# Two-layer graph network on one core: order of the first loads and checks, and SyncE's row numbers without range checks

## The chip, the cores and the metric

The kernel runs on one core of a Trainium2 chip. The metric is the device time of one execution in microseconds (us); lower is better. The core's engines run their own instruction streams: PE (TensorE), DVE (VectorE), ACT (ScalarE), POOL (GpSimd) and SP (SyncE), and meet at semaphores. Sixteen DMA engines move data for all of them.

## The reference

12500 nodes of 128 floats, 400000 edges sorted by their target. Both layers normalize the node rows (layer norm, then relu), gather the source row of each edge, and sum the edges' messages into the target nodes.

```python
edge_index = jnp.stack([src, dst])
h = jnp.maximum(_layernorm(x, axis=-1), 0.0)
x = x + _L0_gnn_ref(h, edge_index, edge_weight, L0_gnn_W, L0_gnn_b)
h = jnp.maximum(_layernorm(x, axis=-1), 0.0)
x = x + _L1_gnn_ref(h, edge_attr_4, edge_attr_8, L1_gnn_W_up_s, ..., edge_index)
```

In layer 0 a message is the edge's weight times the row, and the sum goes through a 128x128 matrix and a bias. In layer 1 the rows first go through an "up" product, an edge's message is a product of its row, four edge attributes and the output of a small network (8 to 64 to 64 to 128) of its eight features, and the sums go through an output product.

## The kernel before, in words

**Start.** x (98 blocks of 128 nodes) comes into SBUF in four parts and a tail (L298, L301; `X_PARTS`: tiles 0-1, 2-5, 6-9 and 10-13 of seven blocks each), all issued by SP before anything else. ACT issues the loads that the checks of the edge order need: the first target of each of 128 stretches (L486), the first and the last target of each of 625 work items, single numbers that lie far apart (L489, L490, the "bounds"), the whole of dst (L492), and a weight matrix (L493). SP then issues the first edge lists (L315), 43 small weight loads (L321), and, as each of the 14 tiles is normalized, its store into the node table in DRAM (L325).

VectorE makes the statistics of a tile (`row_stats`, L703 to L710) and its scales (`row_scales`, L716 and L718), and ScalarE the square root and the normalization (`norm`, L503). Between the tiles VectorE finds out whether the edges allow the quick path of one pass. `vote_bounds` takes the bounds (L724 to L727), waits until TensorE has turned them into columns (L1020 to L1024), and compares how far the targets of an item spread (L729 to L740); `compare` and `vote_order` see whether dst is sorted (L745, L752), `judge` sums the votes. Here one pass is enough.

**Layers.** Edges are handled in items of five tiles of 128 edges (640 edges, with targets in a window of 64 nodes): five items make a body, five bodies a macro-tile, 25 macro-tiles a layer. POOL gathers the source rows of each tile with one indirect DMA (L464), 124 or 125 a macro-tile, into a ring of five items. It waits until the picks (node numbers) of an item are there and the rows that stood in its place have been used. TensorE sums the messages with one-hot matrices, in layer 1 after the products on ScalarE and VectorE (the last of them is L939).

**SyncE in the layers.** `store_body` runs once a body: it stores two finished blocks and (layer 1) loads two blocks of x1 for the output sum (L345, L350; VectorE uses them at L889). The macro-tile's first body loads the edge lists of the next. The other four fetch the rows of one edge tile of the next macro-tile, which POOL thus needn't gather: `far_rows` reads eight node numbers from SBUF into registers (L355) and issues eight one-row DMAs (L359). It is called four times a body, 16 times a macro-tile and 384 times a layer (24 macro-tiles). TensorE, ScalarE and VectorE wait for these rows at the fifth item of a macro-tile, POOL does not.

The order of the work is the order in which the program is written; each engine goes through its stream, and nothing is moved by a planner. The read of the numbers:

```python
loads, nodes = nc.values_load_multi_w_load_instructions(
    raw_ends[G * BODY - 1:G * BODY, 0, r:r + FAR_GATHERED // 2], [mybir.EngineType.SP],
    min_val=0, max_val=N - 1)
for i, node in enumerate(nodes):
    sp.dma_start(rows[r + i:r + i + 1, SLOTS, :], L.table[ds(node, 1), :]).then_inc(L.far_in, 16)
```

Of the kernel before, what the change touches and what calls it, by code (L numbers as in the profile page):

```python
# [25 lines left out]
def build_gnn(nc, x, src, dst, ea4, ea8, ew, W0, b, Wus, Wuv, A1, b1, A2, b2, A3, Wos, Wov, out):  # L26
# [11 lines left out]
    N, E = x.shape[0], src.shape[0]  # L38
# [29 lines left out]
    with ExitStack() as ctx:  # L68
# [3 lines left out]
        def sem(name):  # L72
            return ctx.enter_context(nc.semaphore(name))
# [94 lines left out]
        order_in = sem("order_in")  # L168
        bounds_in = sem("bounds_in")
        bounds_f_set = sem("bounds_f_set")  # L170
        bounds_turned = sem("bounds_turned")
        fallen = sem("fallen")
        w_t_in = sem("w_t_in")
# [119 lines left out]
        def _(sp):  # L293
            rows_of = lambda table, t: table[ds(t * GW, GW), :].rearrange("(b p) d -> p b d", p=P)
            cut = lambda ap: ap.rearrange("p (b d) -> p b d", d=P)
            for i, (a, z) in enumerate(X_PARTS):
                to = min(z * GB, NB - 1)
                sp.dma_start(cut(arena[:, a * GW:to * P]),  # L298
                             x[a * GW:to * P, :].rearrange("(b p) d -> p b d", p=P)).then_inc(x_in[i], 16)
# [52 lines left out]
            def far_rows(L, m, at):  # L352

                for r in range(at, at + FAR_GATHERED // 2, FAR_GATHERED // 2):
                    loads, nodes = nc.values_load_multi_w_load_instructions(  # L355
                        raw_ends[G * BODY - 1:G * BODY, 0, r:r + FAR_GATHERED // 2], [mybir.EngineType.SP],
                        min_val=0, max_val=N - 1)
                    for i, node in enumerate(nodes):
                        sp.dma_start(rows[r + i:r + i + 1, SLOTS, :], L.table[ds(node, 1), :]).then_inc(L.far_in, 16)  # L359

# [121 lines left out]
        def _(act):  # L482
            def copy(to, of, **k):
# [5 lines left out]
            act.dma_start(raw_bounds[:, 0, :], bounds[:, :, 0], allow_slow_non_contiguous=True).then_inc(bounds_in, 16)  # L489
            act.dma_start(raw_bounds[:, 1, :], bounds[:, :, G * P - 1],  # L490
                          allow_slow_non_contiguous=True).then_inc(bounds_in, 16)
            act.dma_start(d1, dst.rearrange("(r c) -> r c", r=P)).then_inc(order_in, 16)  # L492
            act.dma_start(w_t[:, :], W0).then_inc(w_t_in, 16)  # L493

# [185 lines left out]
        def _(dve):  # L680
# [3 lines left out]
            def link(ins):  # L684

                links[0] += 1
                ins.then_inc(chain, 1)
                dve.wait_ge(chain, links[0])
# [11 lines left out]
            def row_stats(t, count, lo):  # L700

                for g in range(GB):
                    last = v.bn_stats(stats[:, lo + g, :], arena[:, ds(t * GW + g * P, P)])  # L703
                last.then_inc(stats_done, 1)
                after(dve, dve_turn, stats_done, 2 * count + 1)
                for g in range(GB):
                    last = v.bn_aggr(moments[:, lo + g, :], stats[:, lo + g, :])
                last.then_inc(stats_done, 1)
                dve.wait_ge(stats_done, 2 * count + 2)
                v.tensor_scalar(spread[:, lo:lo + GB], moments[:, lo:lo + GB, 1], EPS, None, ALU.add  # L710
                                ).then_inc(var_ready, 1)

            def row_scales(count, lo):

                dve.wait_ge(sd_ready, count + 1)
                v.reciprocal(scales[:, 0, lo:lo + GB], deviations[:, lo:lo + GB]).then_inc(inv_ready, 1)  # L716
                dve.wait_ge(inv_ready, count + 1)
                v.scalar_tensor_tensor(out=scales[:, 1, lo:lo + GB], in0=moments[:, lo:lo + GB, 0], scalar=-1.0,  # L718
                                       in1=scales[:, 0, lo:lo + GB], op0=ALU.mult, op1=ALU.mult).then_inc(ln_ready, 1)

            def vote_bounds():

                dve.wait_ge(bounds_in, 32)
                v.tensor_scalar(base_f[:, 1:NIT + 1], raw_bounds[:, 0, :], float(CAP), None, ALU.min)  # L724
                v.tensor_copy(last_nodes, raw_bounds[:, 1, :]).then_inc(bounds_f_set, 1)
                dve.wait_ge(bounds_f_set, 1)
                v.tensor_scalar(ends[:, 0:1], base_f[:, 1:2], float(P - W), None, ALU.subtract)  # L727
                dve.wait_ge(bounds_turned, 1)
                link(v.tensor_copy(bounds_f, bank[1][0:NBODY, 0:2 * BODY + 3]))  # L729
                v.tensor_tensor(spans[:, 0:BODY], bounds_f[:, BODY + 3:2 * BODY + 3], bounds_f[:, 0:BODY],  # L730
                                ALU.subtract)
                v.scalar_tensor_tensor(out=spans[:, BODY:2 * BODY], in0=bounds_f[:, 1:BODY + 1], scalar=-1.0,
                                       in1=bounds_f[:, 0:BODY], op0=ALU.add, op1=ALU.subtract)
                v.scalar_tensor_tensor(out=spans[:, 2 * BODY:3 * BODY], in0=bounds_f[:, 3:BODY + 3],
                                       scalar=float(W - P), in1=bounds_f[:, 0:BODY], op0=ALU.add, op1=ALU.subtract)
                link(v.tensor_scalar(ends[:, 1:2], base_f[:, NIT:NIT + 1], -1.0,
                                     float((LAST + 1) * P + W - 1), ALU.mult, ALU.add))
                v.tensor_reduce(small[0:NBODY, 2:3], spans, axis=AX.X, op=ALU.max)
                link(v.tensor_reduce(small[0:1, 3:4], ends, axis=AX.X, op=ALU.max))
                link(v.tensor_scalar(small[0:NBODY, 2:4], small[0:NBODY, 2:4], W - 0.5, None, ALU.is_gt))  # L740

            def compare():

                dve.wait_ge(order_in, 32)
                v.tensor_tensor(falls, d1[:, 0:C1 - 1], d1[:, 1:C1], ALU.subtract).then_inc(fallen, 1)  # L745
                link(v.tensor_tensor(small[0:P - 1, 1:2], d1[0:P - 1, C1 - 1:C1], small_i[0:P - 1, 1:2], ALU.is_gt))

            def vote_order():

                dve.wait_ge(consts, 3)  # L750
                dve.wait_ge(fallen, 1)
                link(v.tensor_reduce(small[:, 0:1], falls, axis=AX.X, op=ALU.max))  # L752
                link(v.tensor_scalar(small[:, 0:1], small[:, 0:1], 0.5, None, ALU.is_gt))
                dve.sem_inc(votes, 1)

            def judge():

                dve.wait_ge(counted, 1)

                link(v.tensor_reduce(flag[:, 1:2], bank[0][:, 0:4], axis=AX.X, op=ALU.add))  # L760
                link(v.tensor_scalar(flag[:, 0:1], flag[:, 1:2], 1.0, None, ALU.min))
                link(v.tensor_scalar(flag[:, 1:2], flag[:, 0:1], -1.0, 1.0, ALU.mult, ALU.add))
                link(v.tensor_scalar(base_f[:, :], base_f[:, :], flag[0:1, 1:2], None, ALU.mult))
                link(v.tensor_scalar(flag[:, 2:3], flag[:, 0:1], float(PASSES - 1), 1.0, ALU.mult, ALU.add))
                v.tensor_copy(small_i[:, 0:1], flag[:, 2:3]).then_inc(passes_ready, 1)

            vote_bounds()
            for i, (a, z) in enumerate(X_PARTS):
                dve.wait_ge(x_in[i], 16 if z < NBG else 32)
                for t in range(a, z):  # L770
                    row_stats(t, t, GB * t)
                    if t:
                        row_scales(t - 1, GB * (t - 1))
                    if t == 1:
                        compare()
                    if t == 4:
                        vote_order()
                    if t == 6:
                        judge()
# [463 lines left out]
```

## Time and profile before

| what | value |
|---|---|
| time, median of 3 runs | 7877.71 us (7875.16 to 7878.12) |
| the profiled execution's own time | 7873.27 us |
| its span | 7871.5 us |
| POOL busy | 5876.0 us (75%) |
| PE busy | 5683.4 us (72%) |
| DVE busy | 3993.9 us (51%) |
| ACT busy | 3229.7 us (41%) |
| mean granted TensorE clock | 0.972 |

The page's shares are means over three stretches: the start up to the first gather, layer 0, and layer 1 from about 4000 us on. SP has no busy time in it: its instructions are register work and DMA issues, and they are seen as "SPq" in timelines and in the chain. "issue" is time for which the profile shows no wait. In layer 0 POOL has long stretches in the chain, in layer 1 PE, ACT, DVE and SPq take turns with it, so that a share of the whole says little: what an engine waits for in its own stretch has to be read.

### The profile page before, as it was taken

What the parts mean: (1) busy time and instruction counts of PE and PEld (TensorE: products, weight loads), DVE (VectorE), ACT (ScalarE), POOL (GpSimd) and SP (SyncE); (2) the same over time, 40 slices, a digit from 0 to 9 for tenths busy, and PEclk for the clock granted to TensorE, in tenths of its full rate; (3) what the DMA queues carried; (4) which work ended last, traced back from release to release, by engine and by line L of the source; (5) the groups of instructions that cost most, each with busy time, mean ns of one, the idle gap of its engine ahead of it and who ended that gap; (6) DMA issues with size and microseconds to landing.
All of it is one profiled execution on the core that took longest, in us unless ns stands there. A gap on an engine that the chain in (4) does not pass through costs nothing.

```text
span 7871.5 us, 194968 instructions
## 1 busy us (share of the span) xinstructions
PE 5683.4 (72%) x29983; PEld 4913.7 (62%) x29983; DVE 3993.9 (51%) x13894; ACT 3229.7 (41%) x10347; POOL 5876.0 (75%) x6217
## 2 busy tenths in 40 slices
PE   3555555555555555555589899889999988998899
PEld 2444444444444444444477778778877877877787
DVE  5333333333333333333356667666666766666666
ACT  2111111111111111111157677667767776777677
POOL 4777777777777777777777777777777777777777
PEclk9999999999999999999999999999999999999999
DMA  4222222222222222222222222222222222222222
GB/s 109 63 63 63 63 63 64 63 63 63 64 63 62 64 63 62 63 64 63 63 68 68 72 68 68 71 69 68 68 73 67 68 67 73 68 66 71 70 67 70
DMA packets 461950, 528.76 MB, mean 67 GB/s; under 512 B 189579, under 2 KB 355749, under 8 KB 461100
## 3 DMA queue, kind: packets, MB, share of 16 engines
q0 software_dynamic: 199120, 407.74, 19.9%
q1 hardware_dynamic: 260432, 113.36, 5.3%
q14 instruction: 714, 5.85, 0.2%
q10 hardware_dynamic: 1676, 1.67, 0.1%
q8 instruction: 8, 0.13, 0.0%
HBM read 466.38 MB, written 55.88 MB: 66 GB/s over the span
## 4 chain that ended last, share of the span: by engine, by line
POOL 33%; issue 29%; PE 15%; SPq 14%; ACT 3%; DMA 2%; POOLq 1%; DVE 1%; ACTq 1%; DVEq 0%
POOL rows L464 33%; SPq L359 6%; PE bank L1169 5%; SPq L355 5%; PE bank L1084 3%; PE bank L1067 2%; PE bank L1073 2%; ACT arena L484 2%; SPq L366 2%; PE bank L1047 1%; POOLq L258 1%; PE bank L1059 1%; DMA rows<-up_table,picks 1%; SPq L350 1%; ACTq L484 1%
## 5 line engine op out<-in xcount | busy, mean ns | idle before, releaser
L464 POOL DMA_INDIRECT rows<-h_table,picks x3101 | 2931.9, 945 | 1023.0 <-issue 1019.6
L464 POOL DMA_INDIRECT rows<-up_table,picks x3101 | 2926.5, 944 | 958.3 <-issue 909.9
L1157 PE MATMUL bank<-hot,rows 128*128 128x64 f32 x6250 | 1441.7, 419 | 946.7 <-DMA rows<-h_table,picks 946.7
L1157 PEld LDWEIGHTS bank<-hot,rows 128*128 128x128 f32 x6250 | 1382.7, 330 | 1007.1 <-issue 763.1
L1169 PEld LDWEIGHTS bank<-hot,scratch 128*128 128x128 f32 x12500 | 1654.0, 201 | 300.9 <-DVE scratch L939 160.4
L484 ACT ACTIVATE arena<-rows,arena 128x128 f32<-128x128 f32 x6250 | 1783.0, 363 | 36.6 <-issue 13.9
L1169 PE MATMUL bank<-hot,scratch 128*128 128x64 f32 x12500 | 1632.6, 280 | 100.8 <-DVE scratch L939 100.5
L838 DVE TENSOR_TENSOR agg<-bank,agg 128x64 f32 x626 | 141.0, 225 | 1878.2 <-PE bank L1157 1763.5
L1084 PE MATMUL bank<-a_pair,scratch 128*128 128x256 f32 (+1 forms) x3756 | 1002.7, 378 | 0.0
L484 ACT ACTIVATE picks<-src_t 128x5 int32 (+1 forms) x1255 | 257.4, 206 | 1727.0 <-DMA rows<-h_table,picks 1481.5
L925 DVE TENSOR_REDUCE arena<-arena 128x64 f32<-128x192 f32 x1250 | 533.0, 426 | 809.9 <-ACT arena L484 803.3
L854 DVE TENSOR_SCALAR hot<-iota_free,dst_t,w_edge 128x64 f32<-128x64 f32 x3130 | 784.4, 338 | 113.8 <-issue 69.9
L936 DVE TENSOR_TENSOR scratch<-arena,bank 128x384 f32<-128x384 f32 x1250 | 806.2, 645 | 8.1 <-issue 4.3
L914 DVE TENSOR_TENSOR arena<-rows,bank 128x128 f32<-128x128 f32 x2500 | 683.2, 315 | 52.7 <-DMA rows<-up_table,picks 43.3
L559 ACT ACTIVATE arena<-bank,b_col 128x480 f32 (+1 forms) x504 | 561.1, 1114 | 304.5 <-PE bank L1067 299.4
L1067 PE MATMUL bank<-arena,a_blocks 128*128 (+1 forms) x2016 | 551.3, 398 | 181.3 <-ACT scratch L568 176.8
L1084 PEld LDWEIGHTS bank<-a_pair,scratch 128*128 128x128 f32 x3756 | 648.6, 200 | 36.4
L1073 PE MATMUL bank<-arena,a_pair 128*128 (+1 forms) x1254 | 567.5, 536 | 28.7 <-ACT arena L559 10.3
L1096 PE MATMUL bank<-w_t,scratch 128*128 128x128 f32 x502 | 199.6, 501 | 457.4 <-ACT scratch L484 457.4
L484 ACT ACTIVATE scratch<-agg 128x128 f32 (+1 forms) x502 | 181.3, 361 | 842.1 <-DVE agg L838 767.3
L1067 PEld LDWEIGHTS bank<-arena,a_blocks 128*128 128x128 f32 x2016 | 369.3, 204 | 227.4 <-issue 141.5
L1102 PE MATMUL bank<-w_up,scratch 128*128 128x128 f32 x504 | 193.1, 487 | 359.1 <-DVE scratch L861 353.5
(128 smaller groups left out, 4086.2 us busy)
## 6 DMA issues: line engine op xcount, KB each, us to landing
rows<-h_table,picks POOLq DMA_INDIRECT x3101, 2.8
rows<-up_table,picks POOLq DMA_INDIRECT x3101
rows<-h_table SPq DMA_DIRECT2D x3072, 0.5 KB
rows<-up_table SPq DMA_DIRECT2D x3072, 0.5 KB
up_table<-scratch SPq DMA_DIRECT2D x252, 64.0 KB
x_table<-scratch SPq DMA_DIRECT2D x251, 64.0 KB
scratch<-x_table SPq DMA_DIRECT2D x251, 64.0 KB
out_dram<-arena SPq DMA_DIRECT2D x251, 64.0 KB
```

The costliest lines, as they stand in the source:

```text
L464: pool.indirect_dma_start(out=rows[:, slot(c, j, k), :], out_offset=None, in_=L.table[:, :], in_offset=bass.IndirectOffsetOnAxis(ap=picks[ ...
L484: return nc.scalar.activation(to, of, ACT.Copy, **k)
L559: nc.scalar.activation(hid1[:, ds((n % 2) * BODY * PAIRS, BODY * PAIRS), :].rearrange("p q (b e) -> p e b q", e=NE8) [:, 2 * r:2 * r + 2], ...
L854: last = v.tensor_scalar(hot[:, THIRD[j], t, :], iota_free[:, :], dst_t[:, ds(col + t, 1)], w_edge[:, ds(col + t, 1)], ALU.is_equal, ALU.mult)
L914: last = v.tensor_tensor(scaled[g][:, :, :, 5 + i, :].rearrange("p c k u -> p k c u"), rows[:, slot(c, j, a):slot(c, j, z - 1) + 1, :].rea ...
L925: v.tensor_reduce(scaled[g][:, 0, :, 4, :], scaled[g][:, 1, :, 5:8, :].rearrange("p k i u -> p k u i"), axis=AX.X, op=ALU.add).then_inc(L. ...
L936: v.tensor_tensor(msg[g][:, :, 1:4, :], four[:, :, 1:4, :], wts[:, 0].unsqueeze(2).to_broadcast([P, 2 * (z - a), 3, MUL]), ALU.mult)
L1067: last = mm(to_bank[:, 16 * BODY * PAIRS * i:16 * BODY * PAIRS * (i + 1)], a1_blocks[:, 2 * r + i, :], ef_t[:, :, ds((n % (2 * CH)) * BODY ...
L1073: mm(b_mlp[:, 0:PAIRS * P].rearrange("p (q e) -> p q e", q=PAIRS), a2_pair[:, :], hid1[:, ds((n % 2) * BODY * PAIRS + PAIRS * j, PAIRS), : ...
L1084: last = mm(to[:, :, 64 * (2 * q - a):64 * (2 * q - a + k)], hid2[:, THIRD[j], q, :], a3_pair[:, :].rearrange("p (h x) -> p h x", h=2)[:, ...
L1157: last = mm(b_sums[j][:, 0:W], rows[:, slot(c, j, t), :], hot[:, third, t, :], start=t == 0, stop=t == G - 1)
L1169: last = mm(b_sums[j][:, W * half:W * (half + 1)], msg[g][:, 2 * k + half, :, :].rearrange("p c u -> p (c u)"), hot[:, third, a + k, :], s ...
```

## The change

There are three edits. SyncE issues the first part of x as before, then waits for a new semaphore, `bounds_issued`, which ScalarE raises behind the issue of the two loads of the bounds; parts 1 to 3, the tail and all that follows on SyncE's queue stand behind that wait. `vote_bounds` is cut in two: its three first instructions stay at the head, and the rest, from the wait for TensorE's turned columns on, becomes `vote_spans`, called behind the statistics of tile 0. And the read of eight node numbers in `far_rows` is told to leave out its range checks.

```diff
--- before.py
+++ after.py
@@ -168,6 +168,7 @@
         order_in = sem("order_in")
         bounds_in = sem("bounds_in")
         bounds_f_set = sem("bounds_f_set")
+        bounds_issued = sem("bounds_issued")
         bounds_turned = sem("bounds_turned")
         fallen = sem("fallen")
         w_t_in = sem("w_t_in")
@@ -294,6 +295,8 @@
             rows_of = lambda table, t: table[ds(t * GW, GW), :].rearrange("(b p) d -> p b d", p=P)
             cut = lambda ap: ap.rearrange("p (b d) -> p b d", d=P)
             for i, (a, z) in enumerate(X_PARTS):
+                if i == 1:
+                    sp.wait_ge(bounds_issued, 1)
                 to = min(z * GB, NB - 1)
                 sp.dma_start(cut(arena[:, a * GW:to * P]),
                              x[a * GW:to * P, :].rearrange("(b p) d -> p b d", p=P)).then_inc(x_in[i], 16)
@@ -354,7 +357,7 @@
                 for r in range(at, at + FAR_GATHERED // 2, FAR_GATHERED // 2):
                     loads, nodes = nc.values_load_multi_w_load_instructions(
                         raw_ends[G * BODY - 1:G * BODY, 0, r:r + FAR_GATHERED // 2], [mybir.EngineType.SP],
-                        min_val=0, max_val=N - 1)
+                        min_val=0, max_val=N - 1, skip_runtime_bounds_check_because="src names nodes")
                     for i, node in enumerate(nodes):
                         sp.dma_start(rows[r + i:r + i + 1, SLOTS, :], L.table[ds(node, 1), :]).then_inc(L.far_in, 16)
 
@@ -489,6 +492,7 @@
             act.dma_start(raw_bounds[:, 0, :], bounds[:, :, 0], allow_slow_non_contiguous=True).then_inc(bounds_in, 16)
             act.dma_start(raw_bounds[:, 1, :], bounds[:, :, G * P - 1],
                           allow_slow_non_contiguous=True).then_inc(bounds_in, 16)
+            act.sem_inc(bounds_issued, 1)
             act.dma_start(d1, dst.rearrange("(r c) -> r c", r=P)).then_inc(order_in, 16)
             act.dma_start(w_t[:, :], W0).then_inc(w_t_in, 16)
 
@@ -725,6 +729,9 @@
                 v.tensor_copy(last_nodes, raw_bounds[:, 1, :]).then_inc(bounds_f_set, 1)
                 dve.wait_ge(bounds_f_set, 1)
                 v.tensor_scalar(ends[:, 0:1], base_f[:, 1:2], float(P - W), None, ALU.subtract)
+
+            def vote_spans():
+
                 dve.wait_ge(bounds_turned, 1)
                 link(v.tensor_copy(bounds_f, bank[1][0:NBODY, 0:2 * BODY + 3]))
                 v.tensor_tensor(spans[:, 0:BODY], bounds_f[:, BODY + 3:2 * BODY + 3], bounds_f[:, 0:BODY],
@@ -771,6 +778,8 @@
                     row_stats(t, t, GB * t)
                     if t:
                         row_scales(t - 1, GB * (t - 1))
+                    if t == 0:
+                        vote_spans()
                     if t == 1:
                         compare()
                     if t == 4:
```

SP at the start of its stream: x in parts, then the tail, all into `arena`. Before:

```order
L298 DMA arena<-in_x_dram 128x14x128
L298 DMA arena<-in_x_dram 128x28x128 x2
L298 DMA arena<-in_x_dram 128x27x128
L301 DMA arena<-in_x_dram 84x128 [waits x_zeroed]
L315 DMA raw_ends<-in_src_dram 125x128 [waits turned_0]
```

Now, where `bounds_issued` is raised by ScalarE:

```order
L301 DMA arena<-in_x_dram 128x14x128
L301 DMA arena<-in_x_dram 128x28x128 [waits bounds_issued]
L301 DMA arena<-in_x_dram 128x28x128
L301 DMA arena<-in_x_dram 128x27x128
L304 DMA arena<-in_x_dram 84x128 [waits x_zeroed]
L318 DMA raw_ends<-in_src_dram 125x128 [waits turned_0]
```

The first part goes out as before; the second and all behind it have the new wait ahead of them.

DVE at the start, behind the first two instructions on the bounds (L729 copies the turned columns, `stats` are a tile's statistics). Before:

```order
L727 TENSOR_SCALAR scratch<-base_f 1x1 [waits bounds_f_set]
L729 COPY scratch<-bank 125x13 [waits bounds_turned]
L730 TENSOR_TENSOR scratch<-scratch 125x5 [waits chain]
L732 SCALAR_TENSOR_TENSOR scratch<-scratch 125x5
L734 SCALAR_TENSOR_TENSOR scratch<-scratch 125x5
L736 TENSOR_SCALAR scratch<-base_f 1x1
L738 TENSOR_REDUCE small<-scratch 125x1 [waits chain]
L739 TENSOR_REDUCE small<-scratch 1x1
L740 TENSOR_SCALAR small<-small 125x2 [waits chain]
L703 BN_STATS stats<-arena 128x6 [waits x_in0,chain]
L703 BN_STATS stats<-arena 128x6 x6
L707 BN_AGGR moments<-stats 128x2 [waits stats_done]
```

Now (L736 is the copy of the turned columns):

```order
L731 TENSOR_SCALAR scratch<-base_f 1x1 [waits bounds_f_set]
L707 BN_STATS stats<-arena 128x6 [waits x_in0]
L707 BN_STATS stats<-arena 128x6 x6
L711 BN_AGGR moments<-stats 128x2 [waits stats_done]
L711 BN_AGGR moments<-stats 128x2 x6
L714 TENSOR_SCALAR spread<-moments 128x7 [waits stats_done]
L736 COPY scratch<-bank 125x13 [waits bounds_turned]
L737 TENSOR_TENSOR scratch<-scratch 125x5 [waits chain]
L739 SCALAR_TENSOR_TENSOR scratch<-scratch 125x5
L741 SCALAR_TENSOR_TENSOR scratch<-scratch 125x5
L743 TENSOR_SCALAR scratch<-base_f 1x1
L745 TENSOR_REDUCE small<-scratch 125x1 [waits chain]
```

The statistics of tile 0 have moved ahead of the wait for `bounds_turned`, whose comparisons now stand between tile 0 and tile 1.

SP in layer 0, the first `far_rows` of a macro-tile (layer 1 has the same). Before:

```order
L258 ISA [waits meta_in_0]
L355 TENSOR_LOAD raw_ends [waits sums_0]
L355 ISA x16
L359 ISA
L359 DMA rows<-h_table 1x128
L359 ISA
L359 DMA rows<-h_table 1x128
```

Now:

```order
L259 ISA [waits meta_in_0]
L358 TENSOR_LOAD raw_ends [waits sums_0]
L362 ISA
L362 DMA rows<-h_table 1x128
L362 ISA
L362 DMA rows<-h_table 1x128
```

The 16 instructions behind the read, two for each number, are gone; the address work and the DMAs of the rows stand as before.

## Rows read from the trace of the kernel before

**Rows 1.** Page, chain that ended last: shares of the span by engine.
```profile
POOL 33%; issue 29%; PE 15%; SPq 14%; ACT 3%; DMA 2%; POOLq 1%; DVE 1%; ACTq 1%; DVEq 0%
```

**Rows 2.** Source view of L464: durations ns min/median/max, first and last start.
```profile
L464 POOL DMA_INDIRECT rows<-h_table,picks x3101: 940/944/1146, 90.2 to 3966.1; - x194
L464 POOL DMA_INDIRECT rows<-up_table,picks x3101: 940/944/1030, 3984.1 to 7857.1; - x194
```

**Rows 3.** Windows, L464 alone: us, POOL busy (count), PEclk, DMA share, GB/s.
```profile
1000.00:2000.00 1000.00, 756.14 (x801) 1.00 0.24 63
...
5000.00:6000.00 1000.00, 754.94 (x801) 0.94 0.26 68
```

**Rows 4.** Waits, layer 1: us in total, times, longest us.
```profile
POOL rows L464 <- issue: 882.3, 2894, 0.3
...
DVE arena L889 <- DMA scratch<-x_table: 115.7, 65, 5.2
...
POOL rows L464 <- DVE scratch L939: 37.1, 114, 1.5
```

**Rows 5.** Waits of SyncE's queue, layer 1.
```profile
SPq L259 <- DVE arena L889: 364.1, 62, 25.3
```

**Rows 6.** Chain that ended last, a stretch of layer 1: start us, us, what.
```profile
5148.04 0.56 SPq L355
...
5148.90 0.15 SPq L355
5149.16 0.15 SPq L355
...
5150.81 0.29 SPq L359
```

**Rows 7.** Timeline, start of the program: start us, us, engine line; in brackets idle before.
```profile
1.39 0.85 ACTq L489 DMA_DIRECT2D scratch<-in_dst_dram  x1
...
2.27 6.16 ACTq L490 DMA_DIRECT2D scratch<-in_dst_dram  x1
...
8.47 9.91 ACTq L492 DMA_DIRECT2D rows<-in_dst_dram  x1
...
26.42 0.47 DVE L724 TENSOR_SCALAR base_f<-scratch 1x625 f32<-1x625 int32 x1 [22.63 <-DMA scratch<-in_dst_dram]
...
33.21 0.17 DVE L729 COPY scratch<-bank 125x13 f32<-125x13 f32 x1 [5.75 <-PE bank L1024]
...
34.27 1.45 DVE L703 BATCH_NORM_STATS2 stats<-arena 128x6 f32<-128x128 f32 x7
...
36.56 1.45 DVE L703 BATCH_NORM_STATS2 stats<-arena 128x6 f32<-128x128 f32 x7
...
39.15 3.40 DVE L745 TENSOR_TENSOR agg<-rows 128x3124 int32<-128x3124 int32 x1
```

**Rows 8.** DMA, first 100 us: GB/s in 40 slices; issues, KB each, us to landing.
```profile
GB/s 40 300 224 283 227 113 197 283 343 407 316 296 161 76 46 7 16 9 8 6 16 6 126 288 281 289 145 167 184 184 184 167 149 150 162 109 30 52 52 52
...
h_table<-agg SPq DMA_DIRECT2D x14, 448.0 KB, 3.0
rows<-in_dst_dram ACTq DMA_DIRECT2D x1, 1562.5 KB
arena<-in_x_dram SPq DMA_DIRECT2D x1, 896.0 KB, 8.2
```

**Rows 9.** Timeline, end of the normalization.
```profile
32.72 0.27 SPq L315 DMA_DIRECT2D raw_ends<-in_src_dram  x1
...
55.41 30.85 SPq L325 DMA_DIRECT2D h_table<-agg  x14
...
80.40 5.47 ACT L503 ACTIVATE agg<-arena,scales 128x128 f32<-128x128 f32 x14
...
90.20 1.15 POOL L464 DMA_INDIRECT rows<-h_table,picks  x1 [78.01 <-issue]
```

## Prediction

> **What bounds the kernel now.** I read the chain that ended last first, because one part of the change touches an engine that stands in it: POOL has 33% of the span there, and SyncE's queue 14% [rows 1]. That looks as if SyncE's row transfers were worth shortening. So the next question is whether POOL, the chain's largest engine, ever runs slower than it can. It does not. Layer 0 issues its 3101 gathers between 90.2 and 3966.1 us, layer 1 its 3101 between 3984.1 and 7857.1 us [rows 2]; that is (3966.1 - 90.2) / 3100 = 1.250 us a gather in the first and 1.249 us in the second. Two windows of 1000 us hold 801 gathers each, one out of either layer [rows 3]. The layers differ in everything else: other matrix work, other stores, a much busier SyncE. The same step in both says that a gather costs 0.94 us of POOL and 0.30 us ahead of it whatever the others do. In layer 1, 2894 of the idle times ahead of a gather have no releaser and add up to 882.3 us, 0.305 us each; the 114 that end with a VectorE product add up to 37.1 us, 0.325 us each [rows 4]. Buffer waits beyond the fixed 0.30 us are thus some 3 us in all of layer 1.
>
> The reader is to see that the 7871.5 us are a sum along POOL: 90.2 us until the first gather, 3877 us of gathers, 17 us between the layers, 3874 us of gathers, and 13.5 us after the last one. SyncE stands in the chain because a chain followed back from the end takes whoever released last, not whoever had no slack: ahead of an output sum VectorE does wait for SyncE's load of x1, 115.7 us in 65 times [rows 4], and SyncE waits only 364.1 us in the 3800 us of this window [rows 5], but POOL, five work items ahead, isn't held up by that. Only the first 90.2 us, the seams and the end can give time.
>
> **Range checks.** After a read of eight node numbers, SyncE's next starts are 0.26 us apart, one for each checked number, before the first row goes out [rows 6]. Eight of them are 2.1 us; with 16 blocks of eight in a macro-tile and 384 blocks in a layer this takes 33 us a macro-tile and 800 us a layer off SyncE. What hides them is POOL's 155 us a macro-tile (125 gathers of 1.25 us). I count the part at nothing; its ceiling, while POOL keeps its step, is the 3 us of buffer waits in layer 1. Without POOL as cover it would be worth up to 33 us a macro-tile. What is late next is still POOL.
>
> **Comparisons behind the first statistics.** VectorE got the bounds at 26.42 us after a wait of 22.63 us, then stood idle for 5.75 us while TensorE turned them, and only at 34.27 us began the statistics of tile 0, 2.3 us before those of tile 1 at 36.56 us [rows 7]. The tile's 2.3 us now lie in the idle 5.75 us. The three first instructions on the bounds stay ahead of it. So the order comparison at 39.15 us, 12.7 us behind the bounds, now stands 10.4 us behind them: 2.3 us won on VectorE.
>
> **Parts of x behind the small loads.** Two things move. First the bounds: ScalarE issued their two loads in 0.85 and 6.16 us, up to 8.43 us, and they landed 18 us later, at 26.4 us [rows 7], while x streamed. With SyncE held until ScalarE has issued them, only the first part of x (896 KB, landed 8.2 us after its issue) runs beside them [rows 8]. The landing now lies between 8.5 us (nothing left to fetch when the issue ends) and 26.4 us (no gain). I take 12 us, near the lower end: the DMA engines were down to 113 and 197 GB/s at 12.5 to 17.5 us [rows 8], which I read as small packets that held large ones up, and most of those would now be gone. Then the order comparison comes at 12 + 10.4 = 22.4 us in place of 39.15 us, if the 1562 KB of dst that it compares [rows 8], issued by ScalarE right behind [rows 7], have landed. ScalarE's last normalization ended at 85.87 us [rows 9], 46.7 us after that comparison; it would end at about 69 us.
>
> Second, everything behind the gate on SyncE's queue: three parts of x, the tail, then the edge lists and small weights, 32.72 to 55.41 us, then the 14 stores of the node table [rows 9]. All of it slides by what the x parts slide. The gate opens at 8.43 us at the latest on the old issue times, some 7 us after part 1 went out. The old kernel had moved (40 + 300 + 224 + 283) GB/s x 2.5 us = 2.1 MB by 10 us [rows 8]; now only the first part, 0.9 MB, can have moved: 1.2 MB, or 4.2 us at 283 GB/s, are late. The hole of 12.5 to 17.5 us (0.64 MB short, 2.3 us) is made good if the bounds are through. So I let the queue slide by 2 us. The ends: it gains 2 us if the second issue takes 0.85 us like the first; it loses the full 7 us if nothing is made good.
>
> **The sum.** The stores then start at 57.4 us with eight tiles or more waiting. Backed up, the old kernel moved 288, 281 and 289 GB/s there [rows 8], so 448 KB take 1.60 us. First landing at 57.4 + 3.0 [rows 8] = 60.4 us, the other 13 at 1.60 us each: the table stands at 81.2 us, and ScalarE's 69 + 3.0 us is no longer the bound. From 85.87 + 3.0 to the first gather at 90.20 us [rows 9] were 1.3 us, so the first gather starts at 82.5 us: 7.7 us sooner (11.7 with -2 us of slide, 2.7 with +7). Picks, bounds and plan follow ScalarE and VectorE, which are done earlier still. Span 7871.5 - 7.7 = 7863.8 us, the profiled run's own time 7873.27 - 7.7 = 7865.6 us. The median of the runs shown stands 4.4 us above that run, and takes the same step: 7877.7 - 7.7 = **7870.0 us**.
>
> Here a page gives another price. The Trainium skill, "DMA: Bandwidth & Descriptors", section Specifications, states a fabric ceiling of 435 GB/s; by it 448 KB would take 1.05 us, the stores would end near 74 us, and, an estimate, the gain would be 14 to 15 us. The trace disagrees with its use here: 281 to 289 GB/s with a backlog. I keep the row.
>
> **The rivals.**
> *The bounds stay late* (20%). If they still land near 26 us, or the copy of dst lands after 31 us (22.4 us plus the 8.7 us by which ScalarE would be ahead of the stores), ScalarE and not the stores sets the table, and as little as the 2.3 us of moved statistics is left: 7875.4 us. For it: the element loads may be slow by their number. Against it: the hole in the DMA rate and the 6.16 us issue beside one of 0.85 us.
> *SyncE is the bound of layer 1* (3%). Then 24 times 33 us, 790 us at the very most, would come off: about 7080 us. For it: its 14% of the chain and its short waits. Against it: POOL's step, the same with SyncE idle or full.
> *Slower, by gathers that wait* (4%). SyncE's single rows go out in tighter bursts, and its x1 and edge loads earlier, beside the gathers; rows then land later, TensorE and VectorE fall back, and POOL meets buffers that aren't free. The point that decides is a lag of more than about 25 us behind POOL (five items of 6.25 us less a landing and an issue); the longest buffer wait now is 1.5 us [rows 4]. At 1.5 us in each of 24 macro-tiles: 36 - 7.7 = 28 us slower, 7906 us. Against it: the DMA engines are busy for a quarter of these windows [rows 3], and VectorE's waits for x1 shrink.
> That the parts don't do what they say is out by the order of instructions: the 16 check instructions are gone, the wait and the moved statistics stand there.
>
> **How the numbers follow.** My forecast has 70%, the rivals 20, 3 and 4%; 3% stay for the unforeseen. A measurement of this kernel tells about 0.2%, 15.8 us, from no change. The forecast (2.7 to 11.7 us, up to 14.7 with the buffer waits) and the late bounds lie within that, so 0.89 for the same; faster by more needs the SyncE rival or a sum of all upper ends, 0.06; slower by more is the gather rival and mishap, 0.05. The range takes the forecast's ends and the late bounds: 7877.7 - 14.2 = 7863.5 to 7877.5 us.
>
> **What would show it.** Right: 1.25 us a gather in both layers, first gather at 79 to 87 us, bounds at VectorE before 20 us, no check instructions between SyncE's reads and rows, SyncE waiting over 1000 us in layer 1 with nothing coming of it. Wrong: a gather step away from 1.25 us, buffer waits of POOL far from 37 us, statistics that wait for parts of x or a comparison that waits for dst, or stores that trail ScalarE by 3 us to the last.

## The result, and the profile after

The changed kernel takes 7860.84 us (median of 18 runs, 7859.36 to 7862.92), the kernel before 7875.99 us over the same 18 rounds (7871.65 to 7881.44): a ratio of 0.998 with a 95% interval of 0.9973 to 0.9987. That is 15.2 us, 0.19%, faster; the forecast was 7.7 us, and the time lies below its range. Of the three runs shown ahead of the prediction two were from the upper half of the kernel's own scatter, and so was their median, 7877.71 us.

The profiled execution spans 7859.0 us, 12.5 us less than that of before. The chain that ended last (page, shares of the span by engine) now reads:

```profile
POOL 39%; issue 26%; PE 25%; ACT 4%; DMA 2%; POOLq 2%; ACTq 1%; DVE 1%; DVEq 0%; SPq 0%
```

SyncE's 14% [rows 1] are 0%, PE has taken their place, and the kernel is 0.2% faster: the share was no price. POOL's gathers, source view (durations in ns, then first and last start), answer to [rows 2]:

```profile
L467 POOL DMA_INDIRECT rows<-h_table,picks x3101: 940/944/1146, 80.5 to 3954.9; - x194
L467 POOL DMA_INDIRECT rows<-up_table,picks x3101: 938/944/1030, 3972.8 to 7844.7; - x194
```

The two layers still go at (3954.9 - 80.5) / 3100 = 1.250 and (7844.7 - 3972.8) / 3100 = 1.249 us a gather. The first gather starts at 80.5 us in place of 90.2 us. The differences add up like this: 9.7 us ahead of the first gather, 1.5 us in layer 0, 0.1 us between the layers, 1.1 us in layer 1, 0.1 us behind the last gather.

The start (timeline; start us, us, engine and line; in brackets the idle time before) answers to [rows 7] and [rows 9]:

```profile
2.27 6.03 ACTq L493 DMA_DIRECT2D scratch<-in_dst_dram  x1
...
8.42 1.31 ACTq L496 DMA_DIRECT2D rows<-in_dst_dram  x1
...
12.36 0.47 DVE L728 TENSOR_SCALAR base_f<-scratch 1x625 f32<-1x625 int32 x1 [8.57 <-DMA scratch<-in_dst_dram]
...
13.34 1.43 DVE L707 BATCH_NORM_STATS2 stats<-arena 128x6 f32<-128x128 f32 x7
...
19.16 0.17 DVE L736 COPY scratch<-bank 125x13 f32<-125x13 f32 x1 [3.46 <-PE bank L1033]
...
22.82 3.41 DVE L752 TENSOR_TENSOR agg<-rows 128x3124 int32<-128x3124 int32 x1
...
54.55 19.68 SPq L328 DMA_DIRECT2D h_table<-agg  x14
...
64.03 5.48 ACT L507 ACTIVATE agg<-arena,scales 128x128 f32<-128x128 f32 x14
```

The bounds are at VectorE at 12.36 us in place of 26.42 us. The statistics of tile 0 lie in the time in which VectorE waits for the turned columns, and that idle time has shrunk from 5.75 to 3.46 us. The order comparison begins at 22.82 us (before 39.15 us), ScalarE is done at 64.03 + 5.48 = 69.5 us (before 85.87 us). SyncE's stores of the node table begin at 54.55 us, 0.9 us earlier than before, and from there run back to back for 19.68 us; in the chain the last of them lands at 79.2 us. The first gather follows them, 1.3 us behind, and not ScalarE:

```profile
80.51 1.15 POOL L467 DMA_INDIRECT rows<-h_table,picks  x1 [68.33 <-issue]
```

The DMA view of the first 100 us (GB/s in slices of 2.5 us) answers to [rows 8]:

```profile
GB/s 32 303 32 2 187 364 426 282 291 289 290 292 291 185 51 5 16 8 8 13 13 5 226 282 277 288 278 289 280 286 285 85 20 54 52 51 57 48 51 72
```

Two slices at 32 and 2 GB/s, 5 to 10 us, show the DMA engines with little but the bounds to move. From 12.5 us until x is in, at some 33 us, no hole is left. In the slices from 12.5 to 17.5 us, where the kernel before had 113 and 197 GB/s [rows 8], there are now 364 and 426 GB/s; 1.56 of these 2.0 MB are on ScalarE's queue, which is the copy of dst. Before, that copy went out between 20 and 30 us, in the middle of x. From 57.5 to 77.5 us the stores move 277 to 289 GB/s.

In layer 1 (waits: us in total, times, longest us; POOL and SyncE's queue, the window of [rows 4] and [rows 5]):

```profile
POOL rows L467 <- DVE scratch L948: 35.9, 114, 1.5
```

```profile
SPq L260 <- DVE arena L898: 1171.7, 180, 22.6
```

SyncE now waits 1171.7 us in place of 364.1 us; the 808 us of difference fit the checks (800 us by the prediction). VectorE's 115.7 us of waits for SyncE's loads of x1 are gone from the view. POOL's waits for buffers hardly moved in this one execution.

### The profile page after: what moved, and what is told of

Read it like the earlier page. It is cut to its first block, busy times and chain, and to the rows that moved or that the text cites. A ratio compares the mean times of both kernels' runs of the same rounds, so it can differ in the third digit from the quotient of the medians.

```text
span 7859.0 us, 182680 instructions
## 1 busy us (share of the span) xinstructions
PE 5690.2 (72%) x29983; PEld 4912.8 (63%) x29983; DVE 3992.5 (51%) x13894; ACT 3237.6 (41%) x10347; POOL 5874.5 (75%) x6217
## 4 chain that ended last, share of the span: by engine, by line
POOL 39%; issue 26%; PE 25%; ACT 4%; DMA 2%; POOLq 2%; ACTq 1%; DVE 1%; DVEq 0%; SPq 0%
POOL rows L467 39%; PE bank L1178 9%; PE bank L1093 5%; PE bank L1082 4%; PE bank L1076 4%; ACT arena L487 2%; DMA rows<-up_table,picks 2%; PE bank L1056 1%; POOLq L259 1%; PE bank L1118 1%; PE bank L1068 1%; ACTq L487 1%; DMA rows<-h_table,picks 1%; PE bank L1166 1%; ACT scratch L572 1%
```

## The experiments

"Gate" below is SyncE's wait for `bounds_issued`, "slide" how much later SyncE's queue runs for it. The theory after the result (theory B in the expectations): POOL's fixed step is the bound from the first gather to the last; the start gives some 10 us through the gate; the rest is not the start's but the checks'. Its rival (theory A): nearly all of it is the start, and the rest is scatter. Each table row below compares with runs of the kernel before on the same chip; chips differ, so times of different rows aren't compared.

| run | kernel | time, us | before, same chip | ratio, 95% interval | first gather, us |
|---|---|---|---|---|---|
| e1 | checks left out, nothing else | 7868.90 | 7873.03 | 0.9994 (0.9984 to 1.0003) | 90.3 |
| e2 | gate and moved comparisons | 7865.47 | 7873.03 | 0.999 (0.9981 to 0.9999) | 80.7 |
| e3 | gate alone | 7863.03 | 7873.03 | 0.9986 (0.9977 to 0.9995) | 80.4 |
| e4 | moved comparisons alone | 7870.96 | 7873.03 | 0.9995 (0.9986 to 1.0004) | 87.9 |
| e5 | change, small loads between the stores | 7870.56 | 7890.41 | 0.9975 (0.9965 to 0.9985) | 74.6 |
| e6 | checks left out in layer 0 | 7890.50 | 7890.41 | 1.0001 (0.9992 to 1.001) | 90.3 |
| e7 | checks left out in layer 1 | 7885.81 | 7890.41 | 0.9994 (0.9984 to 1.0003) | 89.7 |
| e8 | checks of layer 1 twice | 8716.79 | 7890.41 | 1.1047 (1.1027 to 1.1068) | 89.6 |
| e9 | the change again | 7862.78 | 7874.10 | 0.9987 (0.9978 to 0.9996) | 80.7 |
| e10 | change, gate opened by the landing | 7861.08 | 7874.10 | 0.9983 (0.9974 to 0.9992) | 81.2 |
| e11 | e5 without the moved comparisons | 7857.90 | 7874.10 | 0.9979 (0.997 to 0.9988) | 76.3 |
| e12 | e5 with the gate one part later | 7867.97 | 7874.10 | 0.9992 (0.9983 to 1.0001) | 86.4 |

### The parts alone: e1 to e4

e1 is the edit to `far_rows` of the change's diff alone, e2 all the others. e3 is e2 without `vote_spans`, e4 is e2 without `bounds_issued`:

```diff
 e1
-                        min_val=0, max_val=N - 1)
+                        min_val=0, max_val=N - 1, skip_runtime_bounds_check_because="src names nodes")
 e3
...
+                if i == 1:
+                    sp.wait_ge(bounds_issued, 1)
...
+            act.sem_inc(bounds_issued, 1)
 e4
+            def vote_spans():
...
+                    if t == 0:
+                        vote_spans()
```

> The kernel before with the range checks left out and nothing else. Theory A (POOL's fixed 1.25 us a gather is the bound, the checks lie beside it): first gather still at 90 us, 1.25 us a gather in both layers, SyncE waiting over 1000 us in layer 1, time 0 to 3 us below the kernel before. Theory B (the checks carry what the start leaves unexplained: 15.2 us between the medians less 9.7 us that the first gather came sooner in the profile): first gather at 90 us too, but the time 4 to 7 us below the kernel before, and a narrower scatter of its runs.

> The gate on the parts of x and the moved comparisons, with the range checks kept. Theory A: first gather at 80.5 us, 9.7 us sooner, and the time 9 to 13 us below the kernel before, nearly all of the change. Theory B: first gather at 80.5 us, the time 9 to 10 us below, 5 us above the changed kernel, with the wide scatter of the kernel before.

> Only the gate on the parts of x; comparisons of the bounds ahead of the first statistics, range checks kept. If the stores of the node table set the first gather, as the profile after says: bounds at VectorE at 12.4 us, order comparison 12.7 us behind them at 25 us, ScalarE's last normalization at 72 us, and the first gather still at 80.5 us. If VectorE's chain still counted: first gather at 82.8 us, 2.3 us later than with both.

> Only the moved comparisons; x ungated, range checks kept. Where ScalarE sets the first gather, as before: bounds at 26.4 us, last normalization 2.3 us sooner at 83.6 us, first gather at 87.9 us, time 2.3 us below the kernel before, which a measurement can hardly tell. If the statistics in the idle time of VectorE were worth nothing: first gather at 90.2 us.

The checks alone bring 4.1 us at the median with the first gather where it was, and the 11 runs lie between 7868.25 and 7870.08 us, while 33 runs of the kernel before on that chip reach from 7868.83 to 7890.81 us, all but one of them under 7880 us. The interval of the ratio still holds 1, as the runs of before scatter; the shape is the finding: without checks every run is about as good as the best with them. That is theory B's number.

The start alone, e2, brings 7.6 us with a scatter of 10.5 us (7863.02 to 7873.54), below both expectations (9 to 13 and 9 to 10 us); e3, with a first gather at the same place, brings 10.0 us, and the 2.4 us between the two show how far scatter goes. The gate alone has the first gather at 80.4 us, the same as gate and moved comparisons together. Its timeline shows why:

```profile
12.21 0.47 DVE L728 TENSOR_SCALAR base_f<-scratch 1x625 f32<-1x625 int32 x1 [8.42 <-DMA scratch<-in_dst_dram]
...
24.94 3.41 DVE L749 TENSOR_TENSOR agg<-rows 128x3124 int32<-128x3124 int32 x1
...
54.55 19.73 SPq L328 DMA_DIRECT2D h_table<-agg  x14
...
66.17 5.48 ACT L507 ACTIVATE agg<-arena,scales 128x128 f32<-128x128 f32 x14
```

ScalarE ends at 66.17 + 5.48 = 71.7 us, 2.1 us later than with both edits, but the stores run from 54.55 us on without a pause in either, and they end last. The moved comparisons alone, e4, do what they should where ScalarE still ends last: first gather at 87.9 us, 2.3 us sooner; the 2.1 us at the median can't be told from scatter. In the change they are hidden behind the stores.

### Where the checks cost: e6 to e8

```diff
 e6 and e7, with L.n == 0 and L.n == 1
-                        min_val=0, max_val=N - 1)
+                        min_val=0, max_val=N - 1, **({"skip_runtime_bounds_check_because": "src names nodes"} if L.n == 0 else {}))
 e8
+                    if L.n == 1:
+                        nc.values_load_multi_w_load_instructions(
+                            raw_ends[G * BODY - 1:G * BODY, 0, r:r + FAR_GATHERED // 2], [mybir.EngineType.SP],
+                            min_val=0, max_val=N - 1)
                     loads, nodes = nc.values_load_multi_w_load_instructions(
```

> The kernel before with the range checks left out in layer 0 alone. If the checks matter where SyncE is nearly full (layer 1, 364 us of waiting left in 3800): no gain here, runs as scattered as those of the kernel before, VectorE's waits for x1 still over 100 us. If what matters is the work itself in either layer: 1.5 to 2 us, half of the 4.1 us of both.

> The kernel before with the range checks left out in layer 1 alone. If the checks matter where SyncE is nearly full: the whole 3 to 4 us of leaving out both, VectorE's waits for x1 gone, runs within 2 or 3 us of each other, hardly a gather step over 1.3 us in layer 1. If either layer counts: 1.5 to 2 us.

> The kernel before with each read of eight node numbers in layer 1 made twice, checks and all, which adds about 2.1 + 0.7 us a block, 45 us a macro-tile, where SyncE waits some 15 us a macro-tile (364 us over 24). If SyncE is the next bound behind POOL, as near as its waits say: it now sets layer 1, 30 us more in each of 24 macro-tiles, about 700 us slower, POOL waiting for buffers and PE for SyncE's rows. If SyncE's work lies beside POOL's with room: within 20 us of the kernel before.

Layer 0's checks are worth nothing that can be seen: 0.1 us the other way, and 11 runs from 7888.01 to 7893.52 us. Layer 1's are worth 4.6 us (3 to 4 us expected), all of it, and the 11 runs lie within 2.1 us (7884.31 to 7886.36). The interval of e7 holds 1, as that of e1 does, but the two sets of 11 runs don't overlap. Both kernels leave out the same number of instructions (188824 are left in either profile), so a shorter program as such is not what helps. Waits of layer 1 in e6, where its checks stand, and then in e7, where they are gone:

```profile
DVE arena L889 <- DMA scratch<-x_table: 102.9, 56, 5.2
...
POOL rows L464 <- DVE scratch L939: 41.7, 117, 1.5
```

```profile
POOL rows L464 <- DVE scratch L939: 32.4, 106, 0.3
```

With the checks VectorE waits 102.9 us for x1, and POOL's longest wait for a buffer is 1.5 us; without them the first is gone from the view and the second is down to 0.3 us, the fixed idle time ahead of a gather. POOL's source views of the two, layer 1, say what that is worth (last start less first start):

```profile
L464 POOL DMA_INDIRECT rows<-h_table,picks x3101: 941/947/1149, 90.3 to 3973.1; - x194
L464 POOL DMA_INDIRECT rows<-up_table,picks x3101: 941/947/1055, 3990.9 to 7875.7; - x194
```

```profile
L464 POOL DMA_INDIRECT rows<-h_table,picks x3101: 941/947/1150, 89.6 to 3972.4; - x194
L464 POOL DMA_INDIRECT rows<-up_table,picks x3101: 941/947/1037, 3990.3 to 7868.7; - x194
```

3884.8 us with the checks and 3878.4 us without. The other profiles sort the same way: e5, without checks on the chip of e6 and e7, has 3878.8 us. On chips where a gather takes 944 ns, those with the checks have 3873.0 us (before), 3874.8 (e2), 3874.7 (e3) and 3875.0 us (e4); those without have 3870.8 (e1), 3871.3 (e9), 3870.7 (e10), 3871.5 (e11), 3872.0 (e12) and 3871.9 us (the change): each of them lower than each of the others, by 3.0 us between the means.

POOL's single steps say where these microseconds sit. From the start of one gather to the next, layer 1 has 1.249 us at the median (1.252 us on the chip of e6 and e7). What the steps over 1.3 us have beyond 1.3 us adds up, with the checks, to 2.3 us (before), 4.2 (e2), 3.7 (e3) and 4.4 us (e4); without them to 1.5 us (the change), 0.2 (e1), 0.5 (e9), 0.1 (e10), 0.3 (e11) and 1.3 us (e12). The means are 3.0 us apart, the same 3.0 us. On the chip of e6 and e7 it is 5.9 us in e6, 0.0 in e7 and 0.2 us in e5. It is a few long steps each: two of 2.4 us in the profile of before, eight of 1.7 to 2.5 us in e6, all of them behind a wait for a buffer that a VectorE product (L939) still reads. e6's profiled execution was the slowest of its 11 runs, that of before was below the median. So the number of long steps fits the scatter, and the narrow spreads of e1 and e7 as well, but there is only one profile of each kernel, and that part is argued.

What makes VectorE late there stays open. Its waits for x1 look like the link from SyncE, but the trace speaks against them. Ahead of four of the eight long steps of e6 VectorE hadn't waited for x1 for over 200 us. And the six waits for x1 of over 4.5 us in e6 come 94 to 95 us behind long steps, in the next macro-tile (steps at 4557.5 and 5178.7 us, waits at 4651.6 and 5273.2 us); the two of over 5 us in the profile of before lie as far behind its two long steps. e6 and e7 show that the checks of layer 1 are the cause; which of SyncE's transfers carries it to POOL no run separates.

e8 loads SyncE with more of the same work, to the end (two runs). Windows of its POOL line (us, POOL busy and count, granted clock, DMA share, GB/s), waits of layer 1, and the chain's shares on its page:

```profile
5000.00:6000.00 1000.00, 616.87 (x653) 0.87 0.21 56
```

```profile
DVE arena L893 <- DMA scratch<-x_table: 975.4, 144, 11.4
POOL rows L468 <- DVE scratch L943: 916.4, 347, 7.5
```

```profile
issue 30%; SPq 29%; POOL 27%; PE 8%; ACT 2%; DMA 1%; POOLq 1%; DVE 1%; ACTq 1%; DVEq 0%
```

653 gathers in 1000 us in place of 801; POOL's 3 us of waits beyond its step have become 916.4 - 347 x 0.30 = 812 us; SyncE's 29% of the chain are now a price, as its 14% before were not. The kernel is 826 us slower, 34 us in each of 24 macro-tiles, where 45 us of added work less 15 us of waiting foretold 30 us. Before the change SyncE was thus 15 us in 155 us, some 10%, from being the bound of layer 1.

### The gate and the stores: e5, e9 to e12

e5 moves the small loads, e10 the point that opens the gate; e11 is e5 with `vote_spans` put back into `vote_bounds`, e12 is e5 with `i == 2` at the gate. e9 is the change itself.

```diff
 e5
-            for to, of in loads:
-                sp.dma_start(to, of).then_inc(w_in, 16)
-
+            few = -(-len(loads) // 10)
             for t in range(NBG):
                 sp.wait_ge(normed, t + 1)
                 sp.dma_start(rows_of(h0_table, t), cut(agg[:, NODES + t * GW:NODES + (t + 1) * GW])
                              ).then_inc(h_saved, 16)
+                for to, of in loads[few * t:few * (t + 1)]:
+                    sp.dma_start(to, of).then_inc(w_in, 16)
 e10
...
-                    sp.wait_ge(bounds_issued, 1)
+                    sp.wait_ge(bounds_in, 32)
...
```

> The changed kernel, with the 43 small weight loads no longer ahead of the stores of the node table: SyncE issues a tile's store as soon as it is normalized and five small loads behind each of the first nine stores. If the late stores set the first gather (profile after: ScalarE done at 69.5 us, first gather at 80.5 us): the last store now trails ScalarE by 3 us, first gather at 73 to 75 us, 6 to 7 us below the changed kernel, about 20 us below the kernel before. If something else holds the first gather (picks, bounds, the 2.9 us of DMA behind each store): still at 80 us, no gain on the changed kernel.

> The changed kernel once more, beside variants on the same chip, so that its parts can be added up there. If the parts add: the start (8 to 10 us) and the checks (4 us) make 12 to 15 us below the kernel before. First gather at 80.5 us.

> The changed kernel with SyncE's gate opened by the landing of the bounds (12.25 us) in place of their issue (8.4 us). If SyncE's queue slides with the gate, as the prediction had it: all behind the gate 3.9 us later, first gather at 84.4 us, 3.9 us slower than the change. If the data rate sets the end of x and other transfers (the 1562 KB of dst) fill the time: stores start within 1 us of 54.5 us, first gather at 80 to 81.5 us.

> The kernel with the small loads between the stores, with the comparisons of the bounds put back ahead of the first statistics. Behind the late stores this order was worth nothing (first gather 80.4 us with the gate alone, 80.5 us with both). If ScalarE sets the first gather once the stores keep up: 2.3 us later, 76.9 us against 74.6 us. If the stores or the edge lists still set it: 74.6 us as before.

> The kernel with the small loads between the stores, with the gate one part later: parts 0 and 1 of x go out at once, parts 2 and 3 behind the bounds. If large packets beside the bounds are what held them up: bounds at VectorE later than 12.3 us, 15 to 22 us, and the first gather later by as much as that, 77 to 84 us. If it is the later parts alone: bounds at 12 us, first gather at 74 us.

e5 takes the small loads out of the stores' way. The last stores now follow ScalarE, and POOL follows at 74.56 us:

```profile
63.68 6.20 SPq L326 DMA_DIRECT2D h_table<-agg  x5
...
64.00 5.47 ACT L507 ACTIVATE agg<-arena,scales 128x128 f32<-128x128 f32 x14
...
74.56 1.71 POOL L467 DMA_INDIRECT rows<-h_table,picks  x1 [62.38 <-issue]
```

It is 19.9 us (0.25%) faster than the kernel before on its chip, as expected, and by the median the fastest version here relative to the kernel before (its interval overlaps with those of e9 to e11). e11, the same without the moved comparisons, has its first gather at 76.3 us on another chip: 1.75 us later, near the 2.3 us that the move is worth where ScalarE counts. e9 has the change 11.3 us faster, a little under the 12 to 15 us expected and close to the 4.1 + 7.6 = 11.7 us of e1 and e2; the first 18 rounds had 15.2 us, with intervals that overlap. Its first gather is at 80.7 us again.

e10 opens the gate 4.4 us later than the change does (12.8 us against 8.4 us), when the bounds are in. Timeline, the start of VectorE's work on the bounds and the stores:

```profile
12.87 0.47 DVE L726 TENSOR_SCALAR base_f<-scratch 1x625 f32<-1x625 int32 x1 [9.08 <-DMA scratch<-in_dst_dram]
...
55.36 19.71 SPq L327 DMA_DIRECT2D h_table<-agg  x14
```

The stores start only 0.8 us later. What is held back at the gate isn't lost: dst comes in meanwhile (185 and 396 GB/s from 10 to 15 us) and is out of the way after. e12 lets part 1 of x out beside the bounds:

```profile
24.91 0.47 DVE L728 TENSOR_SCALAR base_f<-scratch 1x625 f32<-1x625 int32 x1 [21.11 <-DMA scratch<-in_dst_dram]
```

Only 1.5 us of the 14 us are left: it is part 1 of x beside the bounds that held them up. Whether by the size of its packets or by their number, no run separates. Bounds and first gather (86.4 us) both come later than the 15 to 22 us and 77 to 84 us expected.

## Why the prediction was wrong

**The bound.** POOL's step, 1.250 and 1.249 us, is the same after, and SyncE as the bound of layer 1 was rightly kept out: e8 shows what that looks like, and at what load it comes.

**The start.** The mechanism was right: the bounds at 12.4 us (12 forecast), the comparison at 22.8 us (22.4), ScalarE done at 69.5 us (69), the stores as the last to end, 1.3 us behind them the first gather. That the bounds came within 0.4 us of the forecast is in part luck: 12 us was picked between 8.5 and 26.4 us, not worked out. Mis-sized was one term, the slide of SyncE's queue: +2 us forecast, -0.9 us measured. The step that failed is what makes the late bytes good. "1.2 MB are late" was right: by 10 us the changed kernel has moved (32 + 303 + 32 + 2) GB/s x 2.5 us = 0.9 MB, the kernel before 2.1 MB. But the prediction filled the hole of 12.5 to 17.5 us up to 283 GB/s only, 0.64 MB or 2.3 us. The slices have 364 and 426 GB/s there in place of 113 and 197, 1.2 MB more: all of it. The held parts of x left the DMA engines to the copy of dst, whose issue took 1.31 us in place of 9.91 us, and later had them to themselves. e10 shows the same: 4.4 us more of gate, 0.8 us more of slide. So the stores began 2.9 us sooner than forecast and, at some 1.66 us each and not 1.60, left 2.0 us of it to the first gather (80.5 against 82.5 us).

The Trainium skill, "DMA: Bandwidth & Descriptors", section "Issuing engines are not separate DMA queues", says that DMAs of all issuing engines run on the same 16 DMA engines and interleave. e10 and e12 agree from either side: what one queue holds back the other uses (0.8 us of slide for 4.4 us), and what both issue at once waits for one another (bounds at 24.9 us against 12.4 us). The same page's 435 GB/s for the fabric, which the prediction weighed against the row, stands as a ceiling, with 426 GB/s in one slice of x and dst; as a price for the backed-up stores it fails again, at 277 to 289 GB/s.

**The moved comparisons.** Counted as 2.3 us of VectorE's time, and rightly as nothing in the sum, as the stores end later. e3, e4 and e11 show all three: nothing behind the gate, 2.3 us alone, 1.75 us once the stores keep up.

**The range checks.** Counted at nothing, with a ceiling of 3 us from POOL's waits in one profiled execution. This step failed, and with it "Only the first 90.2 us, the seams and the end can give time". They are worth 4.1 us (e1) and 4.6 us (e7) at the median, and 3.0 us of POOL's layer 1 between the profiles, all of it in long steps. The row that gave the ceiling was right for its execution, but that execution lay below the median (own time 7873.27 us against 7875.99 us) and had the shortest layer 1 of the four with checks (3873.0 us); others lose more there. The rival of gathers that wait had the buffers that aren't free, with the sign turned: POOL already met them now and then, and with less work on SyncE it meets fewer.

**The base.** The median of three runs, 7877.71 us, was 1.7 us above that of 18. Added up, the 9.2 us between forecast and result are 2.0 us of start, some 4 us of checks and 1.7 us of base; about 1.5 us stay within the scatter. The 1.5 us that layer 0 is shorter in the profile are scatter too: the ten profiles on chips where a gather takes 944 ns have 3874.4 to 3876.2 us there, with checks and without in no order. Two smaller figures of the prediction don't come out of its own terms: ScalarE would have been 9.1 us ahead of the stores (81.2 - 72.1), not 8.7 us, and the range's 14.2 us should have been the 14.7 us named above it; neither would have put the result inside.

## What to carry to other kernels

The engine with a constant step was the bound here, and a chain's share of another engine no price: 14% of SyncE went for 4 us, while 45 us more a macro-tile made it the bound for 826 us. Here a load gated behind smaller ones was late not by the gate (4.4 us more in e10) but by what the DMA engines couldn't use meanwhile (0.8 us); so put first what is small and waited for, and keep cheap loads out of the way of stores that end last. Where runs scatter by 10 us, one execution's waits didn't bound what a fix is worth: take several profiles before a wait is priced at nothing.

## What the runs showed of the hardware

The chips differ: on one, the kernel before took 7873.03 us (33 runs), on another 7890.41 us (25 runs, all but one of them over 7886 us). Most of it is POOL's: a gather's median duration was 944 ns in the profile of the kernel before [rows 2] and in those of e1 to e4, on the first chip, and 947 ns in those of e6 and e7 above, where layer 0 goes at (3973.1 - 90.3) / 3100 = 1.2525 us a gather in place of 1.2503; 6200 steps of 2.2 ns more are 13.6 us of the 17.4 us. That is as much as the whole change. The other surprise is how little the element loads need with only the first part of x beside them: 18 us from issue to landing beside all of it, some 4 us so.
